# Another way to the logit columns and their constant in the prologue of a two-layer graph network kernel

## The edit

The low part of w2's own columns gets a semaphore of its own (`s_w2_lo`), which is all that GpSimd waits for now. The logit columns' high parts are written straight from PSUM, and their low parts with one operation each, again from PSUM, without the buffer `u_log`. The constant is formed from products and a row sum on VectorE, and one product with the matrix of ones instead of five small ones; it has its own PSUM bank and semaphores. The vector columns have a semaphore of their own. There are 4 and 5 warm-up products instead of 10 and 8.

```diff
--- before
+++ after
@@ -82,8 +82,9 @@
         ident = sb("ident", [P, P])
         ones = sb("ones", [P, P])
         neg_half = sb("neg_half", [P, TPH])
-        u_log = sb("u_log", [P, DC, LC])
         vec_cols = sb("vec_cols", [P, 3 * DC + 1])
+        c_prod = sb("c_prod", [P, 2 * DC + 1])
+        c_rows = sb("c_rows", [P, 1])
         c_add = sb("c_add", [P, LC])
         logit = sb("logit", [P, NT, LC])
         factor = sb("factor", [P, NT, LC])
@@ -148,7 +149,11 @@
 
         s_par_u = sem("s_par_u")
         s_par_w2 = sem("s_par_w2")
+        s_par_v = sem("s_par_v")
         u_done = sem("u_done")
+        c_rows_done = sem("c_rows_done")
+        c_done = sem("c_done")
+        s_w2_lo = sem("s_w2_lo")
         s_par_w10 = sem("s_par_w10")
         s_par_rest = sem("s_par_rest")
         s_xt = [sem(f"s_xt{i}") for i in range(XC)]
@@ -262,10 +267,12 @@
         flat_xn = xn[:, :, :].rearrange("p a b -> p (a b)")
         wv0_T = flat_xn[:, 0:DC * D].rearrange("p (c n) -> p c n", c=DC)
         bk_rows = flat_xn[:, 1280:1280 + K * D]
-        u_psum = hop[1][:, 0:2 * DC].rearrange("p (c a) -> p c a", c=DC)
-        c_psum = hop[1][:, 2 * DC:2 * DC + 1]
-        WARM_UP = (10, 8)
-        N_U, N_REST = 2, 3
+        u_psum = hop[0][:, 0:2 * DC].rearrange("p (c a) -> p c a", c=DC)
+        c_psum = hop[1][:, 0:1]
+        WARM_UP = (4, 5)
+        N_REST = 3
+        COEF = (1.0 - SLOPE, SLOPE, SLOPE - 1.0, -1.0, 0.0, -SLOPE)
+        U_OF = (0, 0, 1, 1, None, 0)
 
         block = ctx.enter_context(nc.Block())
 
@@ -442,7 +449,7 @@
                 f, g, t = s, s - 1, s - 2
                 if front:
                     if not has_prior(f):
-                        pool.wait_ge(s_w2_ready, 1)
+                        pool.wait_ge(s_w2_lo, 1)
                     for c in range(XC):
                         pool.wait_ge(xt_hi_done, nth(f, XC, c + 1))
                         cols = slice(c * XCW, (c + 1) * XCW)
@@ -507,7 +514,7 @@
         @block.scalar
         def _(act):
 
-            act.dma_start(vec_cols[:, :], vecs).then_inc(s_par_u, 16)
+            act.dma_start(vec_cols[:, :], vecs).then_inc(s_par_v, 16)
             act.wait_ge(s_par_w2, 16)
             nc.scalar.copy(w2_hi[:, :, 0:D], w2_raw).then_inc(s_w2_hi, 1)
 
@@ -700,27 +707,39 @@
                 dve.wait_ge(s_setv, n_set[0])
 
 
+            step(V.memset(ones[:, :], 1.0))
             V.memset(q_lo[E:P, :].bitcast(F32), 0.0).then_inc(s_pad, 1)
-            step(V.memset(ones[:, :], 1.0))
-            dve.wait_ge(u_done, 1)
-            V.tensor_scalar(u_log[:, :, 0], u_psum[:, :, 0], 1.0 - SLOPE, None, ALU.mult)
-            V.tensor_scalar(u_log[:, :, 1], u_psum[:, :, 0], SLOPE, None, ALU.mult)
-            V.tensor_scalar(u_log[:, :, 2], u_psum[:, :, 1], SLOPE - 1.0, None, ALU.mult)
-            V.tensor_scalar(u_log[:, :, 3], u_psum[:, :, 1], -1.0, None, ALU.mult)
-            V.memset(u_log[:, :, 4], 0.0)
+            V.memset(w2_hi[:, :, D + 4].bitcast(F32), 0.0)
+            V.memset(w2_lo[:, :, D + 4].bitcast(F32), 0.0)
             V.memset(c_add[:, 2:3], 0.0)
             V.memset(c_add[:, 3:4], math.log(ROW_EPS))
             V.memset(c_add[:, 4:5], 0.0)
-            V.tensor_scalar(c_add[:, 0:1], c_psum, 1.0 - SLOPE, None, ALU.mult)
-            V.tensor_scalar(c_add[:, 1:2], c_psum, SLOPE, None, ALU.mult)
-            V.tensor_scalar(c_add[:, 5:6], c_psum, -SLOPE, None, ALU.mult)
-            step(V.tensor_scalar(u_log[:, :, 5], u_psum[:, :, 0], -SLOPE, None, ALU.mult))
-            step(V.tensor_copy(w2_hi[:, :, D:D + LC], u_log[:, :, :]))
-            V.tensor_tensor(w2_lo[:, :, D:D + LC], u_log[:, :, :], w2_hi[:, :, D:D + LC].bitcast(F32), ALU.subtract)
+
+            dve.wait_ge(s_par_v, 16)
+            V.tensor_copy(c_prod[:, 2 * DC:], vec_cols[:, 3 * DC:])
+            for a in range(2):
+                last = V.tensor_tensor(c_prod[:, a * DC:(a + 1) * DC], vec_cols[:, a:2 * DC:2],
+                                       vec_cols[:, 2 * DC:3 * DC], ALU.mult)
+            step(last)
+            V.tensor_reduce(c_rows[:, :], c_prod[:, :], AX_X, ALU.add).then_inc(c_rows_done, 1)
+
             dve.wait_ge(s_w2_hi, 1)
-            V.tensor_tensor(w2_lo[:, :, 0:D], w2_raw, w2_hi[:, :, 0:D].bitcast(F32), ALU.subtract)\
-                .then_inc(s_w2_ready, 1)
-            dve.wait_ge(s_w2_ready, 1)
+            V.tensor_tensor(w2_lo[:, :, 0:D], w2_raw, w2_hi[:, :, 0:D].bitcast(F32), ALU.subtract).then_inc(s_w2_lo, 1)
+
+            dve.wait_ge(u_done, 1)
+            for k, (a, coef) in enumerate(zip(U_OF, COEF)):
+                if a is not None:
+                    last = V.tensor_scalar(w2_hi[:, :, D + k], u_psum[:, :, a], coef, None, ALU.mult)
+            step(last)
+            for k, (a, coef) in enumerate(zip(U_OF, COEF)):
+                if a is not None:
+                    last = V.scalar_tensor_tensor(w2_lo[:, :, D + k], u_psum[:, :, a], coef,
+                                                  w2_hi[:, :, D + k].bitcast(F32), ALU.mult, ALU.subtract)
+            last.then_inc(s_w2_ready, 1)
+            dve.wait_ge(c_done, 1)
+            for k in (0, 1, 5):
+                last = V.tensor_scalar(c_add[:, k:k + 1], c_psum, COEF[k], None, ALU.mult)
+            step(last)
 
             def logit_tile(f, nt):
                 dve.wait_ge(xw2_done, nth(f, NT, nt + 1))
@@ -990,18 +1009,16 @@
                     mm(misc[:, 384:384 + P], ident[:, :], ident[:, :], start=True, stop=True)
 
             warm_up(WARM_UP[0])
-            pe.wait_ge(s_par_u, N_U * 16)
+            pe.wait_ge(s_par_v, 16)
+            pe.wait_ge(s_par_u, 16)
             for c in range(DC):
                 for k in range(DC):
-                    mm(u_psum[:, c, :], wv0_T[:, k, c * P:(c + 1) * P], vec_cols[:, 2 * k:2 * k + 2],
-                       start=(k == 0), stop=(k == DC - 1))
+                    last = mm(u_psum[:, c, :], wv0_T[:, k, c * P:(c + 1) * P], vec_cols[:, 2 * k:2 * k + 2],
+                              start=(k == 0), stop=(k == DC - 1))
+            last.then_inc(u_done, 1)
             pe.wait_ge(s_setv, 1)
-            for k in range(DC):
-                for a in range(2):
-                    mm(c_psum, vec_cols[:, 2 * DC + k:2 * DC + k + 1].to_broadcast([P, P]),
-                       vec_cols[:, 2 * k + a:2 * k + a + 1], start=(k + a == 0), stop=False)
-            mm(c_psum, vec_cols[:, 3 * DC:3 * DC + 1].to_broadcast([P, P]), ones[:, 0:1], start=False, stop=True)\
-                .then_inc(u_done, 1)
+            pe.wait_ge(c_rows_done, 1)
+            mm(c_psum, ones[:, :], c_rows[:, :], start=True, stop=True).then_inc(c_done, 1)
             warm_up(WARM_UP[1])
             pe.wait_ge(s_w2_ready, 1)
 
```

## The program it belongs to

```python
def _L0_gnn_ref(X, A, Wv, bv, aw, ab, Wk, bk):
    d = Wv.shape[1]
    Xw = X @ Wv + bv
    sj = Xw @ aw[:d, 0]
    si = Xw @ aw[d:, 0]
    e = leaky_relu(sj[:, None, :] + si[:, :, None] + ab[0], negative_slope=0.2)
    alpha_matrix = A * jnp.exp(e)
    transition = alpha_matrix / (jnp.sum(alpha_matrix, axis=-1, keepdims=True) + 1e-12)
    H = jnp.zeros(X.shape[:-1] + (d,), dtype=X.dtype)
    Xk = X
    for k in range(Wk.shape[0]):
        H = H + Xk @ Wk[k] + bk[k]
        Xk = jnp.einsum('bij,bjd->bid', transition, Xk)
    return relu(H)
...
x = _layernorm(x + _L0_gnn_ref(x, adj, ...))
x = _layernorm(x + _L1_gnn_ref(x, adj, W_qk, W_v))
```

## Where the time went without the edit

| | |
|---|---|
| median of 3 runs | 684.11 us |
| the profiled execution's own time | 681.44 us |
| its span in the profile | 679.6 us |
| PE busy | 660.8 us (97%) |
| DVE, ACT, POOL busy | 441.2, 342.9, 390.3 us |
| chain that ended last | PE 95%, ACT 2%, DVE 2%, issue 1% |
| mean granted TensorE clock | 0.991 |

### One profiled run, no edit

One profiled execution on the slowest core, in us unless ns is written; L12 is line 12 of the kernel. 1 busy time (PEld: TensorE's weight loads), 2 busy tenths in 40 slices (PEclk: granted clock), 3 DMA queues, 4 the chain that ended last, 5 costly groups with the idle time before them and its releaser, 6 DMA issues.

```text
span 679.6 us, 14839 instructions
## 1 busy us (share of the span) xinstructions
PE 660.8 (97%) x4846; PEld 626.9 (92%) x4846; DVE 441.2 (65%) x1346; ACT 342.9 (50%) x816; POOL 390.3 (57%) x443
## 2 busy tenths in 40 slices
PE   8999999999999999999999999999999999999991
PEld 8899989999899998999889998999989999899980
DVE  3735766767647676477675676666765767646476
ACT  5924484246734376362842638525583346713343
POOL 4896677517873288533875257842678417844303
PEclk9999999999999999999999999999999999999996
DMA  8528117354272624527244271624617244222332
GB/s 315 165 72 302 50 43 223 98 167 167 78 233 77 218 75 123 185 77 231 62 155 154 97 242 47 193 99 160 210 35 262 81 162 141 89 98 86 101 109 78
DMA packets 59435, 94.48 MB, mean 139 GB/s; under 512 B 5392, under 2 KB 21904, under 8 KB 59408
## 3 DMA queue, kind: packets, MB, share of 16 engines
q1 hardware_dynamic: 58992, 93.87, 42.2%
q10 hardware_dynamic: 416, 0.27, 0.1%
HBM read 85.72 MB, written 8.39 MB: 138 GB/s over the span
## 4 chain that ended last, share of the span: by engine, by line
PE 95%; ACT 2%; DVE 2%; issue 1%; POOL 0%; DVEq 0%; POOLq 0%
PE hop L982 9%; PE hop L984 9%; PE hop L983 9%; PE hop L1063 9%; PE hop L1062 8%; PE hop L1064 8%; PE gen L982 7%; PE gen L984 7%; PE gen L983 7%; PE misc L982 2%; PE misc L984 2%; PE misc L983 2%; PE si_b L1176 2%; PE si_b L1177 2%; PE hop L1176 2%; PE hop L1177 2%
## 5 line engine op out<-in xcount | busy, mean ns | idle before, releaser
L391 POOL TENSOR_TENSOR a_lo<-m_unit,a_hi 128x512 fp32r<-128x512 f32 x128 | 163.8, 1295 | 32.0 <-ACT a_hi L539 20.8
L982 PE MATMUL hop<-z_cat,a_hi 128*128 128x256 f32 x512 | 144.8, 283 | 0.0
L984 PE MATMUL hop<-z_cat,a_lo 128*128 128x256 f32 x512 | 144.1, 281 | 0.0
L983 PE MATMUL hop<-z_cat,a_hi 128*128 128x256 f32 x512 | 144.0, 281 | 0.0
L1063 PE MATMUL hop<-y_cat,a_hi 128*128 128x258 f32 x480 | 136.0, 283 | 0.0
L1062 PE MATMUL hop<-y_cat,a_hi 128*128 128x258 f32 x480 | 135.8, 283 | 0.0
L1064 PE MATMUL hop<-y_cat,a_lo 128*128 128x258 f32 x480 | 134.3, 280 | 0.0
L479 POOL TENSOR_TENSOR xn<-xw,xn 128x256 f32<-128x256 f32 x64 | 47.2, 738 | 95.0 <-ACT xw L643 95.0
L982 PEld LDWEIGHTS hop<-z_cat,a_hi 128*128 128x128 f32 x512 | 96.4, 188 | 0.0
L983 PEld LDWEIGHTS hop<-z_cat,a_hi 128*128 128x128 f32 x512 | 96.4, 188 | 0.0
L984 PEld LDWEIGHTS hop<-z_cat,a_lo 128*128 128x128 f32 x512 | 96.4, 188 | 0.0
(11 more groups left out here) (190 smaller groups left out, 1482.1 us busy)
## 6 DMA issues: line engine op xcount, KB each, us to landing
m_unit<-adjT_dram SPq DMA_DIRECT2D x128, 256.0 KB, 5.2
stage<-adj_dram SPq DMA_DIRECT2D x128, 256.0 KB, 4.5
stage<-xT_dram SPq DMA_DIRECT2D x32, 256.0 KB, 3.8
xn<-x_dram SPq DMA_DIRECT2D x16, 512.0 KB, 4.8
out_dram<-v_sb SPq DMA_DIRECT2D x14, 512.0 KB, 3.4
out_dram<-v_sb SPq DMA_DIRECT2D x3, 256.0 KB, 2.1
xw<-Wk_dram SPq DMA_DIRECT2D x1, 512.0 KB, 5.8
xn<-bk_dram SPq DMA_DIRECT2D x1, 384.0 KB, 8.0
```

Of the source, the lines that this page charges most:

```text
L391: TT(a_lo[:, jt, cols], m_unit[:, u % MR, :], a_hi[:, jt, cols].bitcast(F32), ALU.subtract)\
L982: mm(o, l_hi, r_hi, start=first, stop=False)
L983: mm(o, l_hi, r_lo, start=False, stop=False)
L984: return mm(o, l_lo, r_hi, start=False, stop=last)
```

## On the chip

The edit hardly moved the run time (-0.42%).

The changed kernel took 679.28 us, the median of 6 runs (678.93 to 679.86); the kernel before took 684.0 us in the same comparison (6 runs, 681.54 to 684.27). The ratio is 0.9958, with a 95% interval of [0.9942, 0.9974]: the change makes the kernel faster, by 0.4%. The two medians alone overstate it. Against the lower group (median 681.4), the changed kernel gains a little over 2 us. The two traces show 1.5 us: spans of 679.6 and 678.1 us, executions of 681.44 and 679.86 us; the traced execution of the changed kernel is the slowest of its six.

The account below looks back on a forecast made before the run. A serial chain through TensorE, VectorE and GpSimd was taken to bound the start, then TensorE. The first real product gains some 3.2 us, less some tenths for slower pace: 2.9 off 684.11 gives 681.2 us, range 680.2 to 682.9.

Parts of the forecast that it names:

- TensorE takes over behind the prologue: From about 18 us on, the chain that ended last is almost only TensorE (95% of the span), so gains arrive whole.
- GpSimd no longer waits for u: Prologue: GpSimd starts near 6.6, its first piece ends near 7.85; first real product from 11.24 to about 8.0, some 3.2 us.
- The u products start when their data lands: Prologue: six fewer warm-up products let TensorE take u near 4.2; u done near 5.2, w2 near 6.8, ahead of xt_lo.
- The constant was in time: Prologue: the constant is only needed by the first logit and is early enough.
- The later rise of TensorE's pace: TensorE at the start: with fewer warm-up products the pace may rise later, costing some tenths of the gain.
- The strongest way to a slower kernel: First real and xw10 products at half pace for 6 to 8 us, costing 3 to 4 us; slower by over 0.2%: 0.04.
- the base: Whole kernel: the time before, 684.11 us, from which the 2.9 us gain was taken off.

Follow-up runs that it names:

- lower group: Unchanged kernel before: 43 of its 55 comparison executions, within 681.0 and 682.1 us (median 681.4).
- upper group: Unchanged kernel before: 12 of its 55 comparison executions, within 683.8 and 684.7 us.

## Review

### Why the prediction was right in its ratio and off in its steps

**The main cause.** The gain comes from the stretch between the u products and the finished operand w2. Before, five small products for the constant, fourteen small VectorE operations and the 0.68 us low part of w2's own columns stood between the end of u at 6.83 us and the end of w2 at 9.74, and GpSimd's first 1.27 us piece behind them. TensorE's part of it, from the timeline of the kernel before (two instructions to a product):

```profile
5.88 0.95 PE L996 MATMUL hop<-vec_cols,xn 128*128 128x2 f32 x8
...
6.69 1.03 PE L1001 MATMUL hop<-vec_cols 128*128 128x1 f32 x8
...
7.58 0.36 PE L1003 MATMUL hop<-ones,vec_cols 128*128 128x1 f32 x2
```

After, it took from 5.53 to 6.46, 0.93 us instead of 2.91, and the first real product started at 8.52 instead of 11.24. With this change and the old 10 and 8 warm-up products the kernel took 679.46 us, against 679.28 for the whole change, while 4 and 5 warm-up products alone made the kernel before slower (683.43, ratio 1.0018 [1.0007, 1.003]), the early low part with its own semaphore alone did not move it (681.22, ratio 1.0006 [0.9991, 1.0022]), and taking only that semaphore out of the changed kernel cost nothing (679.28). The shorter ways of the constant and of the columns were not taken apart from each other, nor tried without the early low part.

**TensorE takes over behind the prologue, so what the prologue gives back arrives whole.** Right. From the second group of transposes to the end of the span the kernel before has 679.6 - 18.35 = 661.25 us, the changed one 678.1 - 16.80 = 661.30. The same difference is 661.2 to 661.5 us in the other six traces.

**GpSimd no longer waits for u, and the first real product moves from 11.24 to about 8.0.** It moved to 8.52, by 2.72 us instead of 3.2. The new path was named (high part of the transposed input, one piece of GpSimd), but the high part was taken to be ready at 6.48, as in the trace before. It was ready at 6.96, since its transfer ended later; in other traces of the changed kernels it was there up to half a microsecond earlier. The separate semaphore was taken for the carrier of the gain. It is not: without it, in a trace with the high part ready at 6.45, GpSimd starts at 6.60, the first real product at 8.02, and the kernel is as fast.

**The u products start when their data lands (near 4.2), u is done near 5.2, w2 near 6.8.** u started at 3.66, was done at 5.53, and w2 at 6.46. The u products were counted with one microsecond, about what they take at the full pace (0.95 us before); so early they ran at the slow one and took 1.87, which their earlier start covered. The constant was in time, as forecast. But that u starts 2.2 us earlier than before brings nothing in the median: with u at 5.97 the kernel took 679.46 us.

**The later rise of TensorE's pace costs some tenths.** This is the mis-sized term: of 3.2 us counted at the first real product the forecast kept 2.9, which leaves some 0.3 us for it, and the traces show 1.2. From the first real product to the thirteenth it is 2.70 us (8.52 to 11.22) instead of 1.53 (11.24 to 12.77), most of them 0.22 us apart instead of 0.12, so that of 2.72 us at the first product 1.55 were left at the transposes, 18.35 against 16.80. More warm-up products ahead of u do not simply cure it: with 8 and 5, TensorE reached its full pace early, idled for 1.09 us, and the granted clock was 0.50 (1.2 of 2.4 GHz) from about 8.3 to 11.8, with the products 0.22 us apart as in the changed kernel (679.62 us). With 10 and 8 the queue stayed filled until 8.90 and the products ran at the full pace from the start; the transposes stood at 16.04, but the median was no lower (679.46 us). The Trainium skill, page "TensorE: Matmul & The Clock Gate", section "Part 1: The HAM clock gate (the "warmup" mystery)", says that "the default state is throttled, and activity releases the throttle"; the traces agree, with the first eight warm-up instructions in 2.08 us and, later in the kernel before, sixteen in 2.03. The same section of the Trainium skill says that the moment of the rise varies between executions of one kernel. The two traces of the kernel before agree as well: their u products took 0.95 and 1.31 us, and the first real product started at 11.24 and 11.69.

**The strongest way to a slower kernel, products at half pace for 6 to 8 us, ending at 685,** did not come about: the half pace lasted 2.6 us from the first real product and cost 1.2. It is what the fewer warm-up products do where the path is not shortened at the same time: in the kernel before, they kept the first products 0.22 apart from 10.98 to 14.2 and put the transposes at 19.36 against 18.35.

**The time.** The ratio of 0.9958 times 684.11 is 681.2 us, which is the forecast number, but this agreement is partly luck: the traced prologue gave back 1.5 us and not 2.9. Against the lower group the gain is 2.1 us on average (681.5 against 679.4); most of the rest comes from the upper group, which lifts the average of the 55 comparison executions to 682.1, and which the forecast did not consider. The measured median, 679.28, lies below the forecast range of 680.2 to 682.9. The step that failed is the base: 684.11 was taken as the time of the kernel in whose trace the 2.9 us were counted. The traced execution had taken 681.44, and in later comparisons 43 of 55 executions took 681.0 to 682.1. From 681.44 the forecast gain of 2.9 gives 678.5, and the trace's own 1.5 gives 679.9; the changed kernel took 678.9 to 679.9. None of its six executions lay more than a microsecond above the others. What the upper group of the kernel before does differently was not seen in a trace. That its TensorE runs slowly longer at the start would fit: with 4 and 5 warm-up products the kernel before is always slow there, and its twelve executions took 682.5 to 683.8. But this was argued and not shown, and those twelve stay below the upper group. The three kernels that ran with 10 and 8 warm-up products (the one before, the same with the early low part alone, and the changed one with the old numbers) each had some executions 2 to 3 us above the rest; the three with 4 and 5 had none in 27 executions. Why is open.

### What to carry to other kernels

Before a shortened path is priced, look for what will end the wait next: here the wait for u gave way to a transfer and a cast that were there 0.5 us later, and a semaphore that looked like the cure was off the path. Warm-up products are a bridge and not only a run-up: in the traces they had to reach up to the first real product, as an idle microsecond in between cost as much as having too few. What the filled bridge saved at the transposes (0.76 us) did not show in the median, though. And when the profiled execution's own time lies 2.7 us below the measured median, as it did here (681.44 against 684.11), take the forecast's base and its range from both.

### What the runs showed of the hardware that was not expected

- A VectorE operation with both sources in SBUF, on 128x12 elements, took 0.17 us with GpSimd idle and, in one trace, 1.13 beside a GpSimd subtraction of 1.27 us, and ended within 0.1 us of the end of that one. The cast of as many elements just before it, with one source, took 0.17 us beside GpSimd. Five operations with one source in PSUM took 0.43 us together beside such GpSimd work. The Trainium skill, page "GPSIMD Engine Reference", section "1. Specifications", says that GpSimd's SBUF interfaces are shared with VectorE, with contention for VectorE instructions with two SBUF inputs; the traces agree, and show that a tiny operation can pay for nearly a whole GpSimd instruction.
- With 8 and 5 warm-up products, an idle stretch of 1.09 us stood before the first real product where the granted clock went to 0.50, although TensorE had run at the full pace just before it. In the kernel before, an idle stretch of 1.40 us before the first real product was followed by products at the full pace (0.13 us apart). So the length of the idle time alone does not tell whether the clock falls.
- The profile's granted clock reads 1.00 in the first microseconds, where the warm-up instructions start 0.25 us apart, twice as far as later. In the changed kernel it reads 1.00 even from 9 to 11 us, where the real products are 0.22 us apart; the same distance stands beside 0.50 in the trace with 8 and 5 warm-up products. At the start of a kernel, the pace of the products is to be read and not that column.
